# Two heads' score products on two halves of TensorE's rows, and a new order of steps in a windowed-attention stage

### What is the reference?

```python
h = emb_table[x] + positional
# attention on layernorm(h); 4096 tokens, 16 heads of 16, windows of 3 x 128 keys
scores = einsum('bhnqd,bhnkd->bhnqk', qb, kwin) / sqrt(256)
mask = (abs(kpos - qpos) <= 128) & (kpos >= 0) & (kpos < S)
attn = softmax(where(mask, scores, -1e30))
h = h + einsum('bhnqk,bhnkd->bhnqd', attn, vwin) @ Wout + bout
# experts on layernorm(h)
gate = softmax(h2 @ Wg + bg); two best, weights renormalised
h = h + sum_e (gelu(h2 @ W1[e] + b1[e]) @ W2[e] + b2[e]) * combine_w[e]
```

### Which lines change?

Each head of a pair gets 64 of the 128 partitions: its query and key stacks lie at partition 0 or 64, 48 rows each, and the maximum's row is number 48 of each half. The query stack has no zeros and holds one head per half; neither stack is cleared any more. A scores product reads 48 rows of one half. The transposed scores are six products of 128 columns, alternately of the two halves and into two banks, in place of three of 256 columns. The values product takes two pairs in one step, still with two heads side by side. The transpose of the maxima moves to bank 7. All side steps are placed anew among the eight pairs of each engine's loop, and the last tiles run through the same loop with four extra turns.

```diff
-        qz = sb("qz", [P, RING, PAIRS, 2, P], F16)
+        qs = sb("qs", [P, RING, PAIRS, P], F16)
-        probs = sb("probs", [P, 4, 3, 2, P], F32)
+        probs = sb("probs", [P, 4, 2, 3, P], F32)
...
-            for u in range(RING):
-                g_.memset(ks[:, u, :, :].rearrange("p q t -> p (q t)").bitcast(F32), 0.0).then_inc(s_zero, 1)
...
-            for u in range(RING):
-                v_.memset(qz[:, u, :, :, :].rearrange("p q a t -> p (q a t)").bitcast(F32), 0.0).then_inc(s_zq, 1)
...
# scalar
+            def exponent(t, p):
+                wait(act, s_pt, t * PAIRS + p + 1)
+                wait(act, s_pv, t * QUADS + p // 2 - 1)
...
+                    if p == 7 and known(t, -1):
+                        att_copy(t - 1)
+                    if known(t):
+                        exponent(t, p)
+                    if p == 2 and known(t, -1):
+                        out_copy(t - 1)
+                    if p == 4 and known(t, -1):
                         att_hi(t - 1)
...
+                    if p == 4 and known(t, -3):
                         x_copy(t - 3)
+                    if p == 6 and known(t, -3):
                         gate_exp(t - 3)
+                    if p == 7 and known(t, -2):
+                        x_hi(*tile(t, -2))
# vector
+                        if p == 0:
+                            residual(*tile(t, -2))
...
+                        if p == 6:
+                            norm2(*tile(t, -2)[1:])
+                    if p == 1 and known(t, 1):
+                        wait(dve, s_mrow[t % RING], (t // RING + 1) * 32)
+                        negate_max(t + 1)
...
+                    if known(t, -1):
+                        if p == 3:
+                            normalise(t - 1)
+                        if p == 5:
+                            att_lo(t - 1)
                     if known(t, -3):
+                        if p == 5:
                             gate_max(t - 3)
+                        for n in ((), (), (), (), (), (), (0, 1), (2, 3, 4, 5, 6, 7, 8))[p]:
+                            route(*tile(t, -3), n)
# tensor
-                nc.tensor.matmul(psum[:, s % 2, 0:3 * P], qz[0:ONES_ROW, u, p, a, :], ks[0:ONES_ROW, u, p, :],
+                rows = slice(a * HALF, a * HALF + MAX_ROW)
+                nc.tensor.matmul(psum[:, s % 2, 0:3 * P], qs[rows, u, p, :], ks[rows, u, p, :],
...
-                    at = (2 + 2 * (p % 2)) * 512 + j * 2 * P
-                    last = nc.tensor.matmul(psum[:, at // 512, at % 512:at % 512 + 2 * P], ks[0:ONES_ROW + 1, u, p, j * P:(j + 1) * P],
-                                            qz[0:ONES_ROW + 1, u, p, :, :], start=True, stop=True)
+                    for a in range(2):
+                        rows = slice(a * HALF, a * HALF + MAX_ROW + 1)
+                        last = nc.tensor.matmul(psum[:, 2 + 2 * (p % 2) + a, j * P:(j + 1) * P], ks[rows, u, p, j * P:(j + 1) * P],
+                                                qs[rows, u, p, :], start=True, stop=True)
...
+                    if known(t):
+                        scores_t(*tile(t), p)
+                    if known(t, 2):
+                        scores(*tile(t, 2), 2 * p)
+                        scores(*tile(t, 2), 2 * p + 1)
+                    if p == 1:
+                        if known(t, -1):
+                            values(*tile(t, -1), QUADS - 1)
+                        if known(t, -4):
+                            rank(t - 4)
                         if known(t, 1):
+                            max_transpose((t + 1) % RING, t + 1)
+                    if p in (3, 5, 7) and known(t):
+                        values(*tile(t), p // 2 - 1)
+                    if p == 3 and known(t, -1):
+                        out_transpose(t - 1)
+                    if p == 4 and known(t, -3):
+                        x_transpose(*tile(t, -3)[1:])
+                    if p == 5 and known(t, -3):
                         gate(t - 3)
+                    if p == 6 and known(t, -1):
+                        att_transpose(t - 1)
                     if p == 7 and known(t, -1):
+                        project(t - 1)
```

More of the change, by code:

```diff
@@ L40 @@
 PAIRS = H // 2
+QUADS = H // 4
 VW = DH + 1
@@ L61 @@
 NEG_BITS = 0xF149
-ONES_ROW = 112
+HALF = P // 2
+MAX_ROW = 48
 LISTED = E * REGION + SLOT
@@ L601 @@
 ROUTE_STEPS = 16
+DRAIN = 4
 def attend(k):
@@ L669, in over_tiles, with known, tile, scores_t_banks @@
         def over_tiles(step):
[L671 to L680, removed]
+            for t in range(TILES + DRAIN):
+                step(t)
+        def known(t, n=0):
+            return 0 <= t + n < TILES
+        def tile(t, n=0):
+            return (t + n) // RING, (t + n) % RING, t + n
+        def scores_t_banks(p):
+            return psum[:, 2 + 2 * (p % 2):4 + 2 * (p % 2), 0:3 * P]
         @block.sync
@@ L686, in load @@
                 t = i * RING + u
-                wait(sp, s_pv, (t - RING) * PAIRS + PAIRS)
+                wait(sp, s_pv, (t - RING) * QUADS + QUADS)
                 at = t * P + (t // NB) * 2 * P
@@ L711, in load_values @@
                 at = t * P + (t // NB) * 2 * P
-                wait(sp, s_pv, (t - 1) * PAIRS)
+                wait(sp, s_pv, (t - 1) * QUADS)
                 sp.dma_start(vs[:, r, :, :, :].rearrange("p j h w -> p j (h w)"),
@@ L724, in max_row @@
                 wait(sp, s_mT, t + 1)
-                sp.dma_start(qz[ONES_ROW:ONES_ROW + 1, u, :, :, :].rearrange("o p a t -> o (p a) t"),
-                             mT[:]).then_inc(s_mrow[u], 16)
+                for a in range(2):
+                    sp.dma_start(qs[a * HALF + MAX_ROW:a * HALF + MAX_ROW + 1, u, :, :],
+                                 mT[a * PAIRS:(a + 1) * PAIRS, :]).then_inc(s_mrow[u], 16)
             def store(i, u):
@@ L736, in store_x, with body @@
                 sp.dma_start(k.x_rows[bass.ds(t * P, P), :], x2[:, u, :]).then_inc(s_xo[u], 16)
-            def body(i, u, t):
+            def body(t):
                 if known(t, 1):
-                    max_row(*ahead(i, u, 1))
+                    max_row(*tile(t, 1)[:2])
                 if known(t, 3):
-                    load(*ahead(i, u, 3))
-                    load_mask(*ahead(i, u, 3))
+                    load(*tile(t, 3)[:2])
+                    load_mask(*tile(t, 3)[:2])
                 if known(t, 1):
-                    load_values(*ahead(i, u, 1))
+                    load_values(*tile(t, 1)[:2])
+                if known(t, -3):
+                    store_x(*tile(t, -3)[:2])
                 if known(t, -2):
[L747 to L750, removed]
+                    store(*tile(t, -2)[:2])
+                if known(t):
+                    load_residual(*tile(t)[:2])
             for t in range(3):
-                sp.wait_ge(s_zero, t + 1)
-                sp.wait_ge(s_zq, t + 1)
                 load(0, t)
@@ L791, in scatter, with select, body @@
                       .then_inc(s_sc1[u], 16)
-            def body(i, u, t):
-                for p in range(PAIRS):
[L796 to L802, removed]
+            def select(t, p):
+                held(pool, k.s_passed, (s_exp, t * PAIRS + p + 1))
+                pr = probs[:, p % 4, :, :, :]
+                g_.affine_select(out=pr[:, :, 0, :], in_=pr[:, :, 0, :], compare_op=ALU.is_ge, fill=0.0, base=0,
+                                 pattern=[[0, 2], [-1, P]], channel_multiplier=1).then_inc(s_sel, 1)
+                g_.affine_select(out=pr[:, :, 2, :], in_=pr[:, :, 2, :], compare_op=ALU.is_ge, fill=0.0, base=0,
+                                 pattern=[[0, 2], [1, P]], channel_multiplier=-1).then_inc(s_sel, 1)
+            def body(t):
+                for p in range(PAIRS):
+                    if known(t):
+                        select(t, p)
+                    if p == 0 and known(t, -3):
+                        x_lo(*tile(t, -3)[1:])
+                    if p == 3 and known(t, -2):
                         inv_std(t - 2)
[L804 to L807, removed]
+                    if p in (5, 6) and known(t, -4):
+                        scatter(*tile(t, -4), (p - 5,))
             over_tiles(body)
[L810 to L817, removed]
             for u in range(RING):
@@ L825, in out_copy @@
             def out_copy(t):
-                wait(act, s_pv, t * PAIRS + PAIRS)
+                wait(act, s_pv, t * QUADS + QUADS)
                 wait(act, s_alo, t)
@@ L1032, in _, with step @@
                     negate_max(0)
[L1034 to L1043, removed]
+            def step(t):
+                for p in range(PAIRS):
                     if known(t, 2):
-                        maxima(*ahead(i, u, 2), t + 2, s)
+                        maxima(*tile(t, 2), 2 * p)
+                        maxima(*tile(t, 2), 2 * p + 1)
@@ new lines, in step @@
+                        if p == 1:
+                            statistics(*tile(t, -2)[1:], 0)
+                        if p == 2:
```

(85 more changed lines are left out.)

112 lines of the change are left out of this document (17 added, 95 removed).

### Where does the old version spend its time?

How to read it: one execution, slowest core, us unless ns; L and a number is a source line. 1 busy time by engine, 2 the same in 40 slices (tenths; PEclk the granted TensorE clock), 3 DMA queues, 4 the chain that set the end, 5 groups by cost and what they waited for, 6 DMA issues and landing times. The chain is left out here.

```text
span 1217.3 us, 31984 instructions
## 1 busy us (share of the span) xinstructions
PE 1048.1 (86%) x9912; PEld 744.2 (61%) x9913; DVE 776.0 (64%) x2701; ACT 541.8 (45%) x967; POOL 646.0 (53%) x928
## 2 busy tenths in 40 slices
PE   0796974999999999999999971599999999999995
PEld 0242430555555555655555650489999899998995
DVE  6676766667888888888888743345554455544452
ACT  2464550455555555555555551333343334433341
POOL 6424241345555665555555662256666666666653
PEclk9978685899999999999999995799999999999998
DMA  6678784344444444445544310233322232222322
GB/s 222 203 239 287 254 287 103 90 94 110 106 105 107 107 114 110 96 113 109 111 104 103 84 45 22 68 38 53 48 46 49 48 52 44 46 48 51 51 45 27
DMA packets 151373, 122.95 MB, mean 101 GB/s; under 512 B 52490, under 2 KB 144906, under 8 KB 151117
## 3 DMA queue, kind: packets, MB, share of 16 engines
q1 hardware_dynamic: 132060, 95.23, 30.0%
q0 software_dynamic: 19200, 26.33, 11.8%
HBM read 84.05 MB, written 37.59 MB: 100 GB/s over the span
## 5 line engine op out<-in xcount | busy, mean ns | idle before, releaser
L902 DVE CUSTOM_DVE_ANT_0 junk<-psum,masks 128x384 bf16<-128x384 f32 x512 | 276.8, 550 | 67.5 <-PE psum L1112 62.0
L863 ACT ACTIVATE probs<-psum 128x768 f32<-128x768 f32 x256 | 207.4, 811 | 210.0 <-PE psum L1126 207.9
L1390 ACT ACTIVATE gel<-psum,b_col 128x256 f32<-128x256 f32 x312 | 131.0, 471 | 254.7 <-PE psum L1527 254.7
L1366 POOL DMA_INDIRECT out<-y,dst_row x78 | 158.0, 2025 | 158.4 <-DVE y L1477 139.6
L798 POOL TENSOR_SCALAR_AFFINE_SELECT probs<-probs 128x256 f32<-128x256 f32 x256 | 107.8, 421 | 230.5 <-ACT probs L863 229.2
L1138 PE MATMUL psum<-probs,vs 128*17 128x128 f32 x3072 | 214.7, 275 | 1.9 <-POOL probs L800 1.4
L1527 PE MATMUL psum<-xT_e,w 128*128 128x256 f16 x1872 | 212.5, 274 | 2.8 <-ACT xT_e L1381 2.8
L1542 PE MATMUL psum<-w,h 128*128 x1872 | 210.6, 273 | 0.0
L1527 PEld LDWEIGHTS psum<-xT_e,w 128*128 x1872 | 183.9, 98 | 25.3 <-issue 3.2
L1112 PE MATMUL psum<-ks,qz 112*128 112x384 f16 x512 | 149.3, 341 | 54.6 <-DMA ks<-valid_row 18.8
L1542 PEld LDWEIGHTS psum<-w,h 128*128 128x128 f16 x1872 | 181.6, 98 | 20.4
(11 more groups left out here) (152 smaller groups left out, 1210.1 us busy)
## 6 DMA issues: line engine op xcount, KB each, us to landing
w_in<-w SPq DMA_DIRECT2D x32, 512.0 KB, 5.4
vs<-v_rows SPq DMA_DIRECT2D x32, 408.0 KB, 4.7
ks<-k_stack SPq DMA_DIRECT2D x64, 192.0 KB
ks<-k_stack SPq DMA_DIRECT2D x64, 96.0 KB
v_rows<-v_t SPq DMA_DIRECT2D x8, 544.0 KB, 4.1
pe_xs<-pe_tab SPq DMA_DIRECT2D x32, 128.0 KB, 4.4
h_rows<-h_t SPq DMA_DIRECT2D x32, 128.0 KB, 4.0
q_stack<-qk SPq DMA_DIRECT2D x32, 128.0 KB, 2.2
```

Source lines behind the costliest of these rows:

```text
L863: a_.activation(probs[:, p % 4, :, :, :].rearrange("p j a t -> p (j a t)"), flat_pt(p), ACT.Exp, scale=SCALE).then_inc(s_exp, 1)
L902: v_.tensor_tensor_reduce(out=junk[:, s % 2, :], in0=psum[:, s % 2, 0:3 * P], in1=masks[:, r, :], scale=1.0, scalar=-3.0e38, op0=ALU.add, ...
L1366: nc.gpsimd.indirect_dma_start(k.out, bass.IndirectOffsetOnAxis(dst_row[:, u, h:h + 1], 0), y[:, u, h, :], None, compute_op=ALU.add).then_ ...
L1390: nc.scalar.activation(gel[:, u % 2, f, :], psum[:, bank, at:at + SLOT], ACT.Gelu_apprx_tanh, bias=k.b1_col[:, bass.ds(e * FC + f, 1)], sc ...
```

### How long did it take before?

| | before |
|---|---|
| median of three runs | 1217.77 us |
| profiled execution: time / span | 1219.09 / 1217.3 us |
| TensorE busy in the span | 1048.1 us (86%) |
| VectorE busy | 776.0 us (64%) |
| ScalarE busy | 541.8 us (45%) |
| GpSimd busy | 646.0 us (53%) |
| row maxima, L902 | 512 of 550 ns, 276.8 us |
| scores, L1112, and transposed scores, L1126 | 149.3 and 127.1 us |
| values product, L1138 | 214.7 us |

### What was expected?

The prediction took TensorE to bound the attention stage before the change and VectorE after it. Tiles falling from 16.2 to 14.8 us, 1.4 less times 32, save 45 us, giving 1173 us, range 1145 to 1207.

### What happened to the run time?

The kernel now needs 2.0% more time.

The kernel became slower: 1245.56 us median (1238.37 to 1264.39, 4 runs) against 1218.76 us before (1216.8 to 1220.38, 4 runs), a ratio of 1.0201 with a 95% interval of 1.015 to 1.0252. Executions of kernels whose TensorE clock falls scatter by up to three per cent, and the ratios here leave out those over 1.5% above the fastest of the same kernel. The four executions of the changed kernel took 1238.37, 1243.72, 1247.39 and 1264.39 us, with a mean granted clock over the whole span of 0.887, 0.883, 0.877 and 0.857: the lower the clock, the longer the run.

A forecast was written before the change was run, and what follows sets the result against it.

The forecast's parts named there:

- TensorE sets the pace, and two heads on two halves of its rows run side by side: Attention stage: TensorE is busy 93.68 of 100 us; side-by-side products save about 0.37 us a pair, 3.0 a tile.
- TensorE falls to some 12 us a tile and VectorE becomes the next bound: Attention stage: VectorE, busy 13.2 of 16.2 us a tile, bounds next; only its idle time can be won.
- 14.8 us a tile at the end: Attention tile: 1.6 us of VectorE's 2.9 us idle time stays, so 1.4 us less a tile, 45 us over 32 tiles.
- The way to the other side: Attention: no overlap of halves, TensorE keeps 15 us, shared bank's six turns add about 1 us a tile; chance slower 0.13.
- The start and the drain: Dropping the clearing of key and query stacks shortens the start by little, inside the range; the drain stays a serial chain.

### Why was the prediction wrong?

The main cause of the loss is TensorE's clock. In the middle of the attention (300 to 660 us) the granted clock went from 1.00 to 0.85: stretches at 2.4 GHz, and others at 1.2 GHz in nearly every tile of 128 tokens. A tile went from 16.2 to 17.35 us, and the 31 tiles lost 28.5 us, of which start and drain gave back 9.2. The number that shows it: in a kernel that differs from the changed one only in the order and the start of its transfers, neighbouring tiles with the same steps took 15.39 us at clock 1.00 and 19.78 at 0.65. By that price the missing 0.15 of the clock is worth some 1.9 us a tile, an estimate from these three numbers, which is more than the tile lost. And useless products put into TensorE's gaps in the changed kernel, about 1.4 us more work a tile at full clock, raised the clock from 0.85 to 0.93 and made it faster, 1.0109 times the kernel before (1.0071 to 1.0146) where it was 1.0201 (1.015 to 1.0252).

- **TensorE sets the pace, and two heads on two halves of its rows run side by side.** Right. Six transposed scores take 0.17 us to the next start where three of double width took 0.42; with the scores a pair takes 0.43 us and not 0.75, a saving of 0.32 where 0.37 was estimated. The row halves alone, in the old order, make the kernel 0.9836 times as long (0.9819 to 0.9852). The Trainium skill, "TensorEngine Tiling (Array Packing)", Key Properties, says that tiles work independently, and the trace agrees.
- **TensorE falls to some 12 us a tile and VectorE becomes the next bound.** The number came out (12.11 us in a tile at full clock), in part by luck: all 3 us were put down to the row halves, which alone took TensorE only from 15.11 to 13.95 us. The new order alone, which was given nothing, took it to 13.44; in it the values product of two pairs in one run takes 1.01 us to the next start at full clock, where the prediction put 1.54. What followed from 12 us was not seen, and this is the step that failed: the sum was made with all durations at the clock of the kernel before, as if it could not change. TensorE lost its full clock in most tiles; at the low clock the values of two pairs take 1.82 us and not 1.01, VectorE waits for TensorE again (30.7 us ahead of the reciprocal in 360 us, 13.0 before), and the tile is longer than before. With the row halves alone TensorE is busy 13.95 of 15.50 us, with the new order alone 13.44 of 15.83, and at both the clock stays at 1.00, but for one tile. Each alone is a gain; the new order alone took 0.9875 (0.9858 to 0.9891). They do not add up, because together they lose the clock; of each alone the gain is measured at full clock.
- **The transfers.** The prediction did not count them. In the new order the maximum rows, which stand ahead of the stacks and the mask in the transfer queue, come one pair later, and the changed kernel waits for masks 15.0 us in all, which the kernel before never did. That wait alone is not the loss: in 300 to 660 us it was 12.2 us with the new order alone, a kernel faster than the one before, and 6.5 in the changed one. But with mask and stacks issued first the changed kernel took 1195 to 1228 us, against 1238 to 1264, and the clock was 0.92, so the late transfers are part of what costs the clock. As the tiles of both kernels at 0.90 are alike (16.80 and 16.84 us), most of what the early transfers won is won by fewer slow tiles and not by the wait itself; that last reading rests on these rows and was not isolated.
- **14.8 us a tile at the end.** Too low by 0.6 even at full clock: with early transfers a tile at 1.00 takes 15.4 us. Of that VectorE is idle 1.5 us, near the 1.6 allowed, but busy 13.9 and not 13.2. Over 31 tiles that would have been a gain of some 24 us, not 45.
- **The way to the other side.** It named about 1 us of waits a tile at the PSUM bank that the side steps share, without overlap of the halves, and 1250 us. The time fits by chance, the mechanism does not: the halves overlap, and when the longest wait at the bank, 1.08 us a tile for the gate's exponent, was cut in half, the kernel stayed at 1.0214 (1.0174 to 1.0254).
- **The start and the drain.** The start won 1.9 us, small as said. The drain with the experts won 7.3, which was not foreseen.

What begins a single fall of the clock stays open. More work for TensorE raised the clock in three comparisons (0.85 to 0.93, 0.86 to 0.95 with the mask issued first, 0.92 to 0.98 with early transfers), but the idle share of a tile does not decide it: with early transfers ten tiles in a row stood at 1.00 with TensorE busy 12.06 of 15.4 us, and with the gaps filled too, at 14.4 of 15.4, a few tiles still stood at 0.90.

### What carries over to other kernels?

When a change takes work from the engine that sets the pace, ask what its clock will do with the idle time, and look for the granted clock beside every duration that goes into the sum: a saving may be worth less than nothing if the engine then runs part of the time at half speed. Two edits that are each a gain should also be timed alone when they are made together, since a loss that only the pair shows points at something both push the same way: here each takes work from TensorE, 1.2 and 1.7 us a tile, and only both together lost the clock in most tiles. Whoever reorders the steps of the compute engines should go through the transfer queue's order too: a wait at its head delays all that stands behind it.

### What did the runs show of the hardware?

- Useless matmuls made a kernel faster: 1245.56 to 1232.86 us with 28 of them a tile, and from a median of 1220.77 to 1202.37 us with early transfers and 31 of them and twelve repeated products.
- The clock fell with no long pause of TensorE ahead of it. In the tile of 19.78 us above, its longest wait before the slow stretch is 0.64 us, and no wait of TensorE in 300 to 660 us of that kernel was longer than 1.1; in these rows of the kernel with early loads the values product that begins at 355.28 is the first slow one (1.31 us where 1.08 is usual), and the transposes behind it are slow in full (1.12 us and not 0.66).

```profile
353.40 0.50 PE L1079 MATMUL psum<-qs,ks 49*128 49x128 f16 x6
354.54 0.81 PE L1062 MATMUL psum<-ks,qs 48*128 48x384 f16 x2 [0.64 <-DVE mx L885]
355.28 1.31 PE L1092 MATMUL psum<-probs,vs 128*17 128x128 f32 x24
356.52 1.12 PE L1102 MATMUL psum<-ident,oT 128*128 128x128 f32 x4
```

- The clock does not simply follow the share of a tile in which TensorE is busy. With early loads it stood at 0.50 for three tiles at the start of the attention, with TensorE busy 19.07 of 20.69 us in the second of them, work that took 11.33 us at 1.00 in the changed kernel, and at 1.00 for ten tiles with 12.06 of 15.4.
- The kernel before is not safe from it either: beside the runs with early loads twelve of its executions took 1217.42 to 1220.88 us at a mean clock of 0.933 to 0.938, and one took 1551.77 us at 0.648.
